# Selective scan with decoded feed-forward weights: index tiles of two steps share one cast, and copies inside SBUF bring the codes to both partition halves

**Profile.** One profiled execution on the slowest core, in us unless ns is written; L12 is line 12 of the kernel. 1 busy time (PEld: TensorE's weight loads), 2 busy tenths in 40 slices (PEclk: granted clock), 3 DMA queues, 4 the chain that ended last, 5 costly groups with the idle time before them and its releaser, 6 DMA issues. The chain is left out here.

```text
span 229.0 us, 3880 instructions; the slowest of 8 cores (219.8 to 229.0 us)
## 1 busy us (share of the span) xinstructions
PE 202.2 (88%) x1456; PEld 114.1 (50%) x1456; DVE 196.7 (86%) x325; ACT 166.7 (73%) x271; POOL 99.2 (43%) x58
## 2 busy tenths in 40 slices
PE   6999499984999889999799996998793699999994
PEld 2443134642655345455355563554351388777761
DVE  0698349999799699998999999989969999999953
ACT  2066547985497988998979999879559568988230
POOL 0300004378729827857785589547450120222100
PEclk9999956998899999999999999999798899999999
DMA  6567350336496974897779979999200000000002
GB/s 119 120 163 252 142 183 4 92 93 195 83 214 196 255 186 128 238 261 225 200 165 222 240 172 236 220 216 196 92 3 0 1 0 3 1 0 3 0 0 92
DMA packets 13554, 29.83 MB, mean 130 GB/s; under 512 B 4416, under 2 KB 4800, under 8 KB 13536
## 3 DMA queue, kind: packets, MB, share of 16 engines
q1 hardware_dynamic: 8592, 21.93, 31.0%
q0 software_dynamic: 2016, 7.47, 17.9%
q10 hardware_dynamic: 2928, 0.19, 1.0%
HBM read 22.87 MB, written 0.56 MB: 102 GB/s over the span
## 5 line engine op out<-in xcount | busy, mean ns | idle before, releaser
L865 PE MATMUL bank<-plane,table 128*64 128x512 fp8e4 (+1 forms) x896 | 103.8, 391 | 4.9 <-DVE plane L641 4.9
L325 POOL TENSOR_TENSOR h<-du,b_rows 128x2048 f32<-128x2048 f32 x15 | 69.2, 4613 | 41.1 <-DVE plane L641 29.2
L707 DVE TENSOR_TENSOR_SCAN h<-bank,h 128x512 f32<-128x512 f32 x64 | 74.1, 1206 | 7.2 <-ACT bank L428 7.1
L865 PEld LDWEIGHTS bank<-plane,table 128*64 128x64 f16 x896 | 52.7, 114 | 50.8 <-issue 11.8
L641 DVE TENSOR_SCALAR plane<-idx_s,side_mask 128x1024 uint16<-128x1024 uint16 (+1 forms) x112 | 51.0, 522 | 0.9 <-ACT idx_s L419 0.7
L428 ACT ACTIVATE bank<-delta,neg_a 128x512 f32<-128x512 f32 x64 | 41.8, 692 | 0.1
L412 ACT CAST w_gu<-bank 128x512 f16<-128x512 f32 (+1 forms) x44 | 24.5, 585 | 13.1 <-PE bank L865 12.9
L419 ACT ACTIVATE idx_s<-idx_in 128x1024 uint16<-128x1024 int32 (+1 forms) x28 | 29.5, 1054 | 1.6 <-DMA idx_in<-in_idx_dn 0.9
L985 PE MATMUL bank<-xt_hi,w_gu 128*128 128x256 f16 (+1 forms) x176 | 29.9, 273 | 0.6 <-ACT xt_hi L563 0.5
L940 PE MATMUL bank<-consts,h 128*128 128x128 f32 x128 | 20.3, 286 | 7.4 <-DVE h L707 6.8
L530 ACT ACTIVATE pair<-bit,lut_s,lut_d 128x512 f32<-128x512 int16 x35 | 25.5, 804 | 0.0
(11 more groups left out here) (108 smaller groups left out, 167.9 us busy)
## 6 DMA issues: line engine op xcount, KB each, us to landing
idx_in<-in_idx_gu SPq DMA_DIRECT2D x20, 512.0 KB, 4.7
b_rows<-b_scratch SPq DMA_DIRECT2D x7, 512.0 KB, 5.5
acc_d<-y_part POOLq DMA_DIRECT2D x7, 512.0 KB, 6.5
z_t<-y_part POOLq DMA_DIRECT2D x6, 512.0 KB, 5.9
idx_in<-in_idx_dn SPq DMA_DIRECT2D x12, 256.0 KB, 5.7
xg_sb<-in_x_gate SPq DMA_DIRECT2D x1, 1024.0 KB, 13.7
idx_in<-in_idx_gu SPq DMA_DIRECT2D x2, 384.0 KB, 5.2
idx_d<-in_idx_dn POOLq DMA_DIRECT2D x1, 640.0 KB, 6.8
```

The lines of the kernel that those rows point to most:

```text
L325: pool.tensor_tensor(h[:, n % HSLOTS], du[:], b_rows[:, g % 2, n % GRP:n % GRP + 1, :].to_broadcast([P, ET, L]), ALU.mult).then_inc(S["db_ ...
L707: dve.tensor_tensor_scan(h[:, n % HSLOTS, et, :], decay_bank(n, et)[:], h[:, n % HSLOTS, et, :], 0.0, ALU.mult, ALU.add).then_inc(S["scan_ ...
L865: m = pe.matmul(bank[DEC_BANK[k % 3]][side * HALF:(side + 1) * HALF, 0:w] .rearrange("p (c n) -> p c n", c=cuts), table[:, b * PLANES + q, ...
```

**Old kernel.**

| what | value |
|---|---|
| time, median of 3 runs | 228.42 us (227.04 to 229.67) |
| the profiled execution's own time | 230.82 us |
| its span (slowest core, 5) | 229.0 us |
| spans of the 8 cores | 219.8 to 229.0 us |
| busy: PE, DVE, ACT, POOL | 202.2, 196.7, 166.7, 99.2 us |
| L707 scans (DVE) | x64, 1206 ns each |
| L641 planes (DVE) | x112, 522 ns each |
| L428 decays (ACT) | x64, 692 ns each |
| L419 casts (ACT) | x28, 1054 ns each, 29.5 us |
| L325 product of a state (POOL) | x15, 4613 ns each |
| idx_in loads, 512 KB, issue to landing | 4.7 us median |
| y_part accumulating transfers, 512 KB | 5.9 and 6.5 us median |
| xg_sb load, 1024 KB, issued at 10.19 us | 13.7 us |
| DVE busy, 60 to 80, 80 to 100, 100 to 120, 120 to 140, 140 to 160 us | 16.48, 19.38, 19.28, 18.73, 18.66 us |
| share of the DMA engines in the same stretches | 0.70, 0.74, 0.78, 0.88, 1.02 |

**Reference program.**

```python
x_dbl = jnp.einsum('ke,bel->bkl', x_proj_w, u)         # u = silu(conv(in_proj(ctx)))
delta = jax.nn.softplus(jnp.einsum('er,brl->bel', dt_proj_w, dt_lo) + dt_proj_b)
def step(state, xs):                                   # 512 steps, 16 states a channel
    d_t, B_t, C_t, u_t = xs
    state = state * jnp.exp(d_t[..., None] * A) + (d_t * u_t)[..., None] * B_t[:, None, :]
    return (state, jnp.einsum('ben,bn->be', state, C_t))
y = (y + D * u) * silu(z)                              # z = layernorm(x)
x = x + y

def _ghost_linear(x, idx, lut):                        # idx int32, 0 to 15
    return jnp.einsum('bsh,oh->bso', x, lut[idx])
h = silu(_ghost_linear(xn, gate_idx, lut)) * _ghost_linear(xn, up_idx, lut)
x = x + _ghost_linear(h, down_idx, lut)                # xn = layernorm(x)
```

**Modification.** Before, each step loaded 128 partitions that held the same 64 rows twice, and was cast alone. Now `load_pair` loads the 64 rows once, the tile of step 2p into partitions 0 to 63 and that of step 2p+1 into 64 to 127 (256 KB each), `cast(p)` turns both into codes in one instruction, and `spread(p)` copies each tile's codes into both halves of `idx_s` by four SBUF to SBUF transfers of 64 rows of 2 KB (128 KB). The planes wait for the two transfers of their tile. The cast of pair p comes behind the copies of step 2p-3; the cast of pair 1 now comes behind all of the u blocks instead of after the third. In SyncE's queue the spread of pair 0 stands behind the load of xg_sb.

```diff
@@ -174,7 +174,8 @@
             xg_sb = sb("xg_sb", [P, ST, HID], stack=decoding)
             sb("beside_planes", [P, PLANES * KG * P - ST * HID], stack=decoding)
             idx_in = sb("idx_in", [P, 2, KG * P], I32, stack=decoding)
-            idx_s = sb("idx_s", [P, 2, KG * P], U16, stack=decoding)
+            code = sb("code", [P, KG * P], U16, stack=decoding)
+            idx_s = sb("idx_s", [P, 2, 2, KG * P], U16, stack=decoding)
         xn = sb("xn", [P, TT, HID])
         xt_hi = sb("xt_hi", [P, ST, TO], F16)
         xt_lo = sb("xt_lo", [P, ST, TO], F16)
@@ -197,6 +198,7 @@
             hs_ready hhi_ready hlo_ready dn_ready out_ready out_stored""".split()
         S = {name: sem(name) for name in names}
         idx_loaded = [sem(f"idx_loaded{i}") for i in range(2)]
+        code_spread = [[sem(f"code_spread{i}{t}") for t in range(2)] for i in range(2)]
         in_loaded = [sem(f"in_loaded{k}") for k in range(KM)]
         conv_step = [sem(f"conv_step{i}") for i in range(2)]
         b_loaded = [sem(f"b_loaded{i}") for i in range(2)]
@@ -228,8 +230,11 @@
         def early(n):
             return max(0, SCAN_STEPS[n + 1] - SCAN_STEPS[n] - 1)
 
-        def idx_count(s):
-            return sum(16 if t < NH else 32 for t in range(s % 2, s + 1, 2))
+        def pair_count(p):
+            return 32 * (p // 2 + 1)
+
+        def code_after(s):
+            return [(s + 3) // 2] if s % 2 == 1 and s + 3 < NS else []
 
         def decay_bank(n, et):
             return bank[DECAY_BANK[(n * ET + et) % DEC_RING]]
@@ -237,19 +242,29 @@
 
         @block.sync
         def _(sp):
-            def load_idx(s):
-                if s >= 2:
-                    sp.wait_ge(S["idx_cast"], s - 1)
-                if s < NH:
-                    w = width(s)
-                    sp.dma_start(idx_in[:, s % 2, 0:w], idx_gu[:, gu_col(s):gu_col(s) + w])\
-                        .then_inc(idx_loaded[s % 2], 16)
-                else:
-                    j = s - NH
+            def load_pair(p):
+                if p >= 2:
+                    sp.wait_ge(S["idx_cast"], p - 1)
+                for t in range(2):
+                    s = 2 * p + t
+                    dst = idx_in[t * HALF:(t + 1) * HALF, p % 2, 0:width(s)]
+                    if s < NH:
+                        src = idx_gu[0:HALF, gu_col(s):gu_col(s) + width(s)]
+                    else:
+                        j = s - NH
+                        dst = dst.rearrange("p (a h) -> p a h", a=2)
+                        src = idx_dn[:, j * HID:(j + 1) * HID].rearrange("(a p) h -> p a h", a=2)
+                    sp.dma_start(dst, src).then_inc(idx_loaded[p % 2], 16)
+
+            def spread(p):
+                w = width(2 * p)
+                sp.wait_ge(S["idx_cast"], p + 1)
+                if p >= 2:
+                    sp.wait_ge(S["planes_ready"], PLANES * 2 * (p - 1))
+                for t in range(2):
                     for side in range(2):
-                        sp.dma_start(idx_in[side * HALF:(side + 1) * HALF, s % 2, :].rearrange("p (a h) -> p a h", a=2),
-                                     idx_dn[:, j * HID:(j + 1) * HID].rearrange("(a p) h -> p a h", a=2))\
-                            .then_inc(idx_loaded[s % 2], 16)
+                        sp.dma_start(idx_s[side * HALF:(side + 1) * HALF, p % 2, t, 0:w],
+                                     code[t * HALF:(t + 1) * HALF, 0:w]).then_inc(code_spread[p % 2][t], 16)
 
             for k in range(KM):
                 sp.dma_start(ctx_sb[:, k, :], ctx_t[k * P:(k + 1) * P, :]).then_inc(in_loaded[k], 16)
@@ -257,32 +272,37 @@
             sp.dma_start(xproj_sb[:], xproj_t.rearrange("(t p) k -> p t k", p=P)).then_inc(S["proj_loaded"], 16)
             sp.dma_start(dt_sb[:], dt_t).then_inc(S["proj_loaded"], 16)
             sp.wait_ge(in_loaded[KM - 1], 32)
-            load_idx(0)
-            load_idx(1)
+            load_pair(0)
+            load_pair(1)
             sp.dma_start(xg_sb[:], x_gate.rearrange("(s p) h -> p s h", p=P)).then_inc(S["xg_loaded"], 16)
-            load_idx(2)
-            load_idx(3)
+            for p in range(2):
+                spread(p)
+                load_pair(p + 2)
 
             sp.wait_ge(S["xdbl_copied"], 1)
             sp.dma_start(b_d, xdbl[DR:DR + DS, :]).then_inc(S["b_stored"], 16)
             sp.wait_ge(S["b_stored"], 16)
 
             sp.wait_ge(S["xp_ready"], ET)
-            for g in range(NGRP):
+            sp.dma_start(b_rows[:, 0, 0], b_d[0, :].partition_broadcast(P)).then_inc(S["b_first"], 16)
+            sp.dma_start(b_rows[:, 0, 1], b_d[1, :].partition_broadcast(P)).then_inc(b_loaded[0], 16)
+
+            def load_b(g):
                 if g >= 2:
-                    for s in range(SCAN_STEPS[(g - 2) * GRP], SCAN_STEPS[(g - 1) * GRP]):
-                        if s + 2 < NS:
-                            load_idx(s + 2)
                     sp.wait_ge(S["db_done"], (g - 1) * GRP - 1)
-                if g == 0:
-                    sp.dma_start(b_rows[:, 0, 0], b_d[0, :].partition_broadcast(P)).then_inc(S["b_first"], 16)
-                    sp.dma_start(b_rows[:, 0, 1], b_d[1, :].partition_broadcast(P)).then_inc(b_loaded[0], 16)
-                else:
-                    sp.dma_start(b_rows[:, g % 2], b_d[g * GRP:(g + 1) * GRP, :].partition_broadcast(P))\
-                        .then_inc(b_loaded[g % 2], 16)
-            for s in range(SCAN_STEPS[DS - 2 * GRP], NS - 2):
-                load_idx(s + 2)
-            sp.wait_ge(S["idx_cast"], NS)
+                sp.dma_start(b_rows[:, g % 2], b_d[g * GRP:(g + 1) * GRP, :].partition_broadcast(P))\
+                    .then_inc(b_loaded[g % 2], 16)
+
+            load_b(1)
+            for n in range(DS):
+                for s in range(SCAN_STEPS[n] if n else 1, SCAN_STEPS[n + 1]):
+                    for p in code_after(s):
+                        spread(p)
+                        if p + 2 < NS // 2:
+                            load_pair(p + 2)
+                if n % GRP == 0 and n // GRP + 2 < NGRP:
+                    load_b(n // GRP + 2)
+            sp.wait_ge(S["idx_cast"], NS // 2)
             sp.dma_start(out_sb[:], x_own.rearrange("(c p) h -> p c h", p=P)).then_inc(S["x_loaded"], 16)
             sp.wait_ge(S["out_ready"], 2)
             sp.dma_start(out[0:P, :], out_sb[:, 0, :]).then_inc(S["out_stored"], 16)
@@ -411,12 +431,13 @@
                     act.wait_ge(S["unit_ready"], k + 1)
                     act.copy(dst, bank[DEC_BANK[k % 3]][:, 0:w]).then_inc(S["unit_copied"], 1)
 
-            def cast(s):
-                act.wait_ge(idx_loaded[s % 2], idx_count(s))
-                if s >= 2:
-                    act.wait_ge(S["planes_ready"], (s - 1) * PLANES)
-                w = width(s)
-                act.activation(idx_s[:, s % 2, 0:w], idx_in[:, s % 2, 0:w], ACT.Exp, scale=LN2)\
+            def cast(p):
+                w = width(2 * p)
+                act.wait_ge(idx_loaded[p % 2], pair_count(p))
+                if p >= 1:
+                    for t in range(2):
+                        act.wait_ge(code_spread[(p - 1) % 2][t], pair_count(p - 1))
+                act.activation(code[:, 0:w], idx_in[:, p % 2, 0:w], ACT.Exp, scale=LN2)\
                     .then_inc(S["idx_cast"], 1)
 
             def decay(r):
@@ -462,8 +483,7 @@
                     act.activation(v_tanh[:, et, :], delta[:, et, :], ACT.Tanh, scale=0.5).then_inc(S["vh_ready"], 1)
                 if i == 0:
                     cast(0)
-                if i == 2:
-                    cast(1)
+            cast(1)
             act.wait_ge(S["vec_loaded"], 48)
             act.activation(neg_a[:], neg_a[:], ACT.Exp).then_inc(S["setup_act"], 1)
             act.preload_act_table_set("softplus")
@@ -488,7 +508,6 @@
                 decay(r)
             copy_units(0)
             decay(DEC_RING)
-            cast(2)
             for tt in range(TT):
                 act.wait_ge(S["ud_ready"], tt + 1)
                 act.copy(acc_d[:, tt, :], bank[TURN_BANK[tt]][:]).then_inc(S["ud_copied"], 1)
@@ -506,19 +525,20 @@
                 if n:
                     for s in range(SCAN_STEPS[n - 1] + early(n - 1), SCAN_STEPS[n]):
                         copy_units(s)
-                        if s + 2 < NS:
-                            cast(s + 2)
+                        for p in code_after(s):
+                            cast(p)
                 if n + 1 < DS:
                     for r in range((n + 1) * ET, (n + 1) * ET + DEC_RING):
                         decay(r)
                     if n == 0:
                         copy_units(1)
-                        cast(3)
+                        for p in code_after(1):
+                            cast(p)
                     weigh(n)
                     for s in range(SCAN_STEPS[n], SCAN_STEPS[n] + early(n)):
                         copy_units(s)
-                        if s + 2 < NS:
-                            cast(s + 2)
```

(6 more changed lines are left out.)

**Estimate beforehand.** VectorE was taken to set the pace from about 38 to 165 us. Terms of -3 (casts), +1 (late spreads) and +1 (start) summed to -1, so 227.5 us, between 223.0 and 233.0.

**Outcome.** The kernel now needs 7.2% more time.

The changed kernel takes 244.84 us (243.54 to 246.56), the kernel before 228.71 us in the same runs: a ratio of 1.072 (95% interval 1.062 to 1.081), 16 us slower. Medians are over all runs of a kernel; ratios leave out runs in which one die was disturbed (longer, at a lower TensorE clock) or that took over 1.5% more than the kernel's fastest. The profiled execution spans 243.7 us on core 7, the slowest; the spans of the eight cores are 230.5 to 243.7 us.

What follows compares the result with a forecast made beforehand.

Steps and rivals of the forecast that it cites:

- Halving the casts gives 3 us: In the scan: 28 casts become 14, taking about 15 us from ScalarE, of which 3 us gained, not 6.9.
- The start loses 1 us, since x_dbl has 3 us of slack: At the start: first planes move from 20.97 to near 25 us, some 3 us are slack, 1 us lost.
- Late spreads inside the scan cost 1 us: In the scan: casts lead their planes by 5 to 8 us, most spreads hide, late ones cost 1 us.
- The strongest way to be slower: Full DMA engines: spreads land 6 to 8 us after casts, VectorE waits in half of 12 pairs, start loses 2-3; 234 us.

**Why the prediction was wrong.**

The forecast was 227.5 us with a range to 233; the kernel took 244.84 us. **Main cause: the codes reach the planes over a new leg, cast, SyncE, transfer inside SBUF (a spread). It took 9.6 us at the start of the kernel and 8.4 us at pair 3 (core 7), where the planes left it 5.8 and 4.5 us, and what SyncE issues behind the spreads came late too.** With the transfers left out (the weights are then not the reference's, but the compute engines do the same work) the kernel took 227.43 us, so the loss hangs on them. Of the 16 us, 8.2 went when only the first four steps were done the old way (236.68 us), and 3.6 when only the loads of B rows were issued ahead of the spreads (241.25 us). With these two edits together, each cast ahead of the weight copies, and 48 of the 56 transfers kept, it took 224.76 us, less than the 228.83 us of the kernel before, measured beside it.

- *Halving the casts gives 3 us.* This step held for the scans, in a kernel without the transfers: the time from the first scan to the last was 130.9 us for 133.7. The whole was only some 1 us shorter (ratio 0.996, 0.993 to 0.999), with the start 0.8 us later. In the changed kernel itself none of the gain is left to see: its scans waited 7.1 us for decays on the slowest core, as before. That it isn't the 15 us of cast time was seen rightly: from state 4 to 10, the states with two steps took 7.6 to 7.8 us without the transfers and 7.6 to 8.2 before, where four scans under a GpSimd product of 4.5 us and eight planes of 3.2 to 3.4 us leave no more.
- *The start loses 1 us, since x_dbl has 3 us of slack.* x_dbl is what the small matmuls ahead of the scans read; its last input, a block of u, stands behind the first planes on VectorE. This step failed, by a factor of eight: with the first four steps done as before the kernel took 236.68 us, 8.2 less than 244.84. The first half of it was named but sized badly. The slack was read from the slowest core, 5, where ScalarE stood 3.36 us for a small load before it copied x_dbl at 26.84 us; over the eight cores the copy starts at 24.8 us, and the wait for the first spread moved it by 4.5 us. In four of the eight cores the planes started not near 25 us but at 26.8 to 27.8. The second half was not seen: the time from the copy of x_dbl to the scans grew from 8.25 to 12.0 us in the median. SyncE issues the spread of pair 1 and two loads ahead of the 32 KB store of B, which then landed in 3.7 us and not 1.6, and in five cores VectorE waited 2.5 to 3.3 us for B rows. In the other three it waited for none, and the blocks of delta u behind small matmuls at the lower clock took 5.4 us and not 2.9. With only the store moved ahead no core waited for B rows, but four had the slow blocks, the time from the copy to the scans was still 10.8 us, and four runs (241.53 to 247.90 us) show no clear gain. So how this half divides between the order and the slow blocks is open.
- *Late spreads inside the scan cost 1 us.* This step failed too. A cast was estimated to lead its planes by 5 to 8 us. In the scan the leads were 4.2 to 12.7 us, and the price is paid where a short one meets a slow transfer: at pair 3 the lead was 4.5 us in every core. In core 7 the cast started at 64.81 us, the codes of its first step were there at 73.20, and the planes waited 3.95 us. The transfer itself took 6.8 us, with the DMA engines 98% busy and a load of 640 KB issued 1.5 us ahead of it, where one of pair 2 took 2.3 us. The time from the scans of state 2 to those of state 3 grew by 4.3 us, of which 2.0 came back in the next. With the cast ahead of the weight copies, in the kernel of 224.76 us, the spread went out ahead of that load, and the two states together took 17.5 us for 20.9. No run moved this cast or this load alone, so its share is read from profiles.
- *SyncE's queue as a path for others* was missing from the sum. A load of B rows that only needed a free buffer stood behind a spread that waited for a cast. It landed at 127.89 us (core 7), when the scans were over, GpSimd's product of 4.5 us ran into the planes and not under the scans, and the time from the scans of state 9 to those of state 10 rose from 7.9 to 12.0 us. With only the order of these loads changed it fell to 8.1 us, and the kernel took 241.25 us. The Trainium skill, "SBUF — State Buffer", section "SBUF: two separate sides", states that GpSimd and VectorE in some of its modes take a shared pair of ports for a whole instruction and the other blocks. The trace agrees: the product took its usual 4.50 us from 128.02 us on, and eight planes begun at 128.24 took 7.43 us, the first of them 4.57.
- *The strongest way to be slower* (full DMA engines, so spreads that land 6 to 8 us after the cast in half of the pairs, and 2 to 3 us at the start, 234 us) pointed the right way and was in part right: it describes pair 3. As the cause of the whole it was wrong. On core 7 the planes inside the scan waited over 1 us at three pairs and not six, and in the kernel of 224.76 us the transfers took longer to land than in the changed one (4.6 us for 3.2 on the slowest cores), with 1.5 us of waiting and not 11.4.

On the queue: moving the 1 MB load from ahead of the first spread to behind it cut the time from the spread's issue to its planes from 8.5 us (core 7) to 4.7 us or less (core 4 of that run) and lengthened the store of B to 6.9 us. The Trainium skill, "DMA: Bandwidth & Descriptors", section "Queues, rings and completion order", states that each DMA engine consumes the descriptors of a ring in order. That the planes wait for a spread behind the megabyte, and not for one ahead of it, agrees with this. But the traces do not show a queue that finishes in order: the megabyte landed at 24.24 us, and of the four transfers behind it (core 7) the two into partitions 64 to 127 landed just after it, at 24.65 and 25.32, and the two into partitions 0 to 63 at 20.78 and 21.82. The planes need both halves.

**What to carry to other kernels.**

A cast replaced by a cast and a copy is not priced by its busy time: follow the datum to its first reader in the place with the least lead (the start, and the first steps of a loop), and ask what stands ahead of it in the issuing engine's program and in its queue. Then ask the same for everything behind the new waits, small stores first; a transfer that needs nothing must not stand behind one that waits. Look also for a single large load that another engine issues at that moment. Read slack on several cores, not on the slowest alone.

**What was not expected of the hardware.**

- A transfer of a spread (64 rows, 128 KB) held SyncE for 582 ns in the median (461 to 2452), and each of the two 256 KB loads of a pair for about 0.6 us (two in 1.21 us), against 328 ns for a load of 512 KB in the kernel before. Six of them take 3.6 us a pair, where two took 0.7. The number of rows is not shown to be the reason: the same 32 KB store of B took 0.33 us to issue in the kernel before, 0.57 in the changed one, directly behind two of these loads, and 0.32 with only the store moved ahead. The reason is open.
- A transfer of 128 KB inside SBUF landed in 2.2 to 2.4 us for pairs 1 and 2, and in 6.8 us at pair 3 with the DMA engines 98% busy (core 7).
- In some cores TensorE's granted clock was 0.50, which is the 1.2 GHz level, for the small matmuls ahead of the scans, and the four blocks of du took 5.4 us and not 2.9: four cores with only the store of B moved ahead, three in the changed kernel, one before. In those four TensorE had stood 3.0 to 6.4 us. Core 7 of the same run stood 6.8 us, and its blocks took 2.9 us. A late transfer can so be paid for twice; when it is, these runs do not show.
